# Attention over head pairs: earlier placements into a third buffer, units weighted in twos, an even spread of maxima

**Trace summary.** One profiled execution on the slowest core, in us unless ns is written; L12 is line 12 of the kernel. 1 busy time (PEld: TensorE's weight loads), 2 busy tenths in 40 slices (PEclk: granted clock), 3 DMA queues, 4 the chain that ended last, 5 costly groups with the idle time before them and its releaser, 6 DMA issues. The chain is left out here.

```text
span 658.6 us, 6910 instructions; the slowest of 8 cores (653.2 to 658.6 us)
## 1 busy us (share of the span) xinstructions
PE 565.0 (86%) x2302; PEld 277.2 (42%) x2302; DVE 437.6 (66%) x814; ACT 280.4 (43%) x462; POOL 332.9 (51%) x158
## 2 busy tenths in 40 slices
PE   1757899798799879869987996999998997999885
PEld 0434453343354334324433542444334454544453
DVE  7658579679269647926973792664127768888475
ACT  2545444344334424533442443343443312788621
POOL 9300858759567846855785776676961200000000
PEclk9957999899989979998997999899997899999999
DMA  8092811820740271073017106200000000000000
GB/s 215 36 204 92 190 65 43 188 77 1 168 127 1 49 175 65 0 158 112 1 33 159 65 0 145 48 1 1 1 0 0 1 0 1 0 1 1 1 1 16
DMA packets 15957, 40.27 MB, mean 61 GB/s; under 512 B 3617, under 2 KB 6049, under 8 KB 15922
## 3 DMA queue, kind: packets, MB, share of 16 engines
q1 hardware_dynamic: 15922, 39.83, 24.2%
HBM read 6.20 MB, written 0.26 MB: 10 GB/s over the span
## 5 line engine op out<-in xcount | busy, mean ns | idle before, releaser
L575 POOL TENSOR_TENSOR prob_sum<-prob_sum,probs 128x1024 f32<-128x1024 f32 x92 | 245.2, 2666 | 85.8 <-ACT probs L649 79.7
L649 ACT ACTIVATE probs<-ps_s 128x512 f32<-128x512 f32 x256 | 146.5, 597 | 188.3 <-PE ps_s L829 185.2
L721 DVE TENSOR_REDUCE maxima<-ps_p 128x1 f32<-128x512 f32 x224 | 146.6, 683 | 117.8 <-PE ps_p L868 116.4
L837 PE MATMUL ps_o<-probs,v_tm 128*64 128x512 f32 x512 | 143.2, 639 | 0.0
L868 PE MATMUL ps_p<-k_hi_lo,q_hi_twice 128*128 128x512 f32 x224 | 101.4, 467 | 29.3 <-issue 22.9
L828 PE MATMUL ps_s<-q_hi_twice,k_hi_lo 128*128 128x512 f32 x256 | 115.8, 452 | 6.1 <-DMA q_lo_shift<-shift_fm 3.1
L829 PE MATMUL ps_s<-q_lo_shift,k_hi_one 128*128 128x512 f32 x256 | 104.4, 408 | 0.0
L828 PEld LDWEIGHTS ps_s<-q_hi_twice,k_hi_lo 128*128 128x128 f32 x256 | 50.7, 198 | 85.4 <-ACT probs L649 68.9
L868 PEld LDWEIGHTS ps_p<-k_hi_lo,q_hi_twice 128*128 128x128 f32 x224 | 43.0, 197 | 89.9 <-issue 67.3
L575 POOL TENSOR_TENSOR prob_sum<-probs 128x1024 f32<-128x1024 f32 x16 | 38.8, 2422 | 69.1 <-ACT probs L649 69.1
L1703 POOL TENSOR_TENSOR rest_fm<-h_fm_e,x_fm 128x256 f32<-128x256 f32 x2 | 1.4, 724 | 129.4 <-DVE h_fm_e L1732 129.4
(11 more groups left out here) (274 smaller groups left out, 637.0 us busy)
## 6 DMA issues: line engine op xcount, KB each, us to landing
swapped<-rot SPq DMA_DIRECT2D x30, 256.0 KB, 2.4
q_hi_twice<-swapped SPq DMA_DIRECT2D x28, 256.0 KB, 4.4
k_hi_lo<-rot SPq DMA_DIRECT2D x16, 256.0 KB, 5.9
q_lo_shift<-rot SPq DMA_DIRECT2D x16, 256.0 KB, 7.0
k_hi_lo<-swapped SPq DMA_DIRECT2D x14, 256.0 KB, 5.4
k_hi_one<-swapped SPq DMA_DIRECT2D x14, 256.0 KB, 7.4
q_hi_twice<-q_hi_twice SPq DMA_DIRECT2D x4, 256.0 KB, 4.1
x_tm<-in_x SPq DMA_DIRECT2D x2, 256.0 KB, 2.8
```

Source lines behind the costliest of these rows:

```text
L575: pool.tensor_tensor(prob_sum[c][:], first[:], probs[u % 4][:], ALU.add).then_inc(added, 1)
L649: act.activation(probs[u % 4][:, h], ps_s[:, i % BANKS], ACT.Exp, scale=DH ** -0.5).then_inc(exp_done, 1)
L721: dve.tensor_reduce(maxima[:, c, j:j + 1], ps_p[:, bank], AX.X, ALU.max).then_inc(prep_read[bank], 1)
L837: last = pe.matmul(ps_o[own[h], :], t.v_tm[:, k], probs[u % 4][:, h], start=(k == 0), stop=(k == TT - 1))
```

**Starting point.**

| | before |
|---|---|
| time, median of 3 (range) | 660.88 us (659.29 to 661.57) |
| profiled execution: its time / span of its slowest core | 660.43 us / 658.6 us |
| steps 1 and 2, span 61 to 170 us: TensorE, VectorE, GpSimd busy | 98.6, 85.3, 76.9 of 109 us, clock 0.96 and 0.97 |
| steps 3 to 7, 170 to 445 us: the same | 243.1, 178.7, 188.5 of 275 us, clock 0.94 |
| step 8, 445 to 494 us: the same | 47.8, 14.8, 36.8 of 49 us, clock 1.00 |
| the layers after, 494 to 659 us: TensorE, VectorE busy | 144.7, 118.8 of 165 us |
| copies of high parts (`q_hi_twice`), issue to landing, median | 4.4 us |
| copies of low k (`k_hi_lo<-rot`), the same | 5.9 us |
| one addition of exponentials on GpSimd (L575), mean | 2.67 us |
| one maximum on VectorE (L721), mean | 0.68 us |

**Reference program.**

```python
q = _apply_rope_subspace((c_q @ w_up_q.T).reshape(b, s, H, DH).transpose(0, 2, 1, 3), DR)
k = _apply_rope_subspace((c_kv @ w_up_k.T).reshape(b, s, H, DH).transpose(0, 2, 1, 3), DR)
v = (c_kv @ w_up_v.T).reshape(b, s, H, DH).transpose(0, 2, 1, 3)
scores = jnp.einsum('bhqd,bhkd->bhqk', q, k) * scale
attn = jax.nn.softmax(scores, axis=-1)
out = jnp.einsum('bhqk,bhkd->bhqd', attn, v)
out = out.transpose(0, 2, 1, 3).reshape(b, s, H * DH) @ w_out.T + residual
```

**Modification.** The placements of a pair are split in three. The wide ones (high parts of q and k, low k) go to three buffers instead of two, and for pairs 3 and on are queued ahead of the shift row of the pair before; the rest (low q, and high k beside the row of ones) follows it. The low part of k is computed ahead of that of q, on slot 37 instead of 43 to 45. The maxima of a steady step go by four slots in five from slot 3, and their two halves are merged by a reduce instead of a two-input maximum. TensorE weights two units after each odd unit instead of one after each unit. Sums, outputs and scalings move some slots later. The scratch memory for DMA descriptors is set to 1024.

```diff
-            self.maxima = [0] * 6 + [1, 1, 1] + [1, 1, 2] * 2 + [1, 1, 1] + [1, 1, 0] * 6 + [1, 1, 2, 1, 1]
-            self.maxima += [0] * (3 * UNITS - len(self.maxima))
+            self.maxima = [0] * 3 + [1, 1, 1, 1, 0] * 7 + [1, 1, 1, 1] + [0] * 6
-            self.vector = rope_at(n + 2, (18, 21, 24, 27, 30, 33), (43, 45))
+            self.vector = rope_at(n + 2, (18, 21, 24, 27, 30, 33), (37, 44))
...
-    for o, slot in enumerate(lo):
+    for o, slot in zip((1, 0), lo):
...
-SUMS_AT, OUT_AT = (6, 29), (18, 39)
+SUMS_AT, OUT_AT = (11, 35), (21, 46)
-SCALE_AT = (3, 10)
+SCALE_AT = (4, 12)
+LAST_SCALE_AT = (3, 10)
+AHEAD = 3
+EARLY_FROM = 3
...
-    q_hi_twice = [[sb(f"q_hi_twice{p}{h}", [P, S], F32R) for h in range(2)] for p in range(2)]
-    k_hi_lo = [[sb(f"k_hi_lo{p}{h}", [P, S], F32R) for h in range(2)] for p in range(2)]
+    q_hi_twice = [[sb(f"q_hi_twice{p}{h}", [P, S], F32R) for h in range(2)] for p in range(AHEAD)]
+    k_hi_lo = [[sb(f"k_hi_lo{p}{h}", [P, S], F32R) for h in range(2)] for p in range(AHEAD)]
...
+        def place_wide(m):
+            wide = m % AHEAD
             sp.wait_ge(hi_done, 2 * m + 1)
+            if m >= AHEAD:
+                sp.wait_ge(qk_done, 2 * UNITS * (m - AHEAD + 1))
...
+            sp.wait_ge(lo_done, 2 * m + 1)
+            for h in range(2):
+                sp.dma_start(raw(k_hi_lo[wide][h], other[h]), rot[1][own[h]]).then_inc(lo_placed[h], 16)
+        def place_rest(m):
...
+            sp.wait_ge(lo_done, 2 * (m + 1))
+            if m < 2:
+                sp.wait_ge(const_set, CONSTS)
+            else:
+                sp.wait_ge(qk_done, 2 * UNITS * (m - 1))
...
         for m in range(PAIRS):
+            if 0 < m < EARLY_FROM:
+                place_shift(m - 1)
+            place_wide(m)
+            if m >= EARLY_FROM:
+                place_shift(m - 1)
+            place_rest(m)
...
-            dve.tensor_tensor(shift_tm[:], maxima[:, 0], maxima[:, 1], ALU.max).then_inc(max_done, 1)
+            dve.tensor_reduce(shift_tm[:], maxima[:].rearrange("p c j -> p j c"), AX.X, ALU.max).then_inc(max_done, 1)
...
-                if n >= 0 and u >= 2:
-                    weigh(n, u - 2)
-                elif n > 0:
-                    weigh(n - 1, UNITS - 2 + u)
+                if u % 2 and UNITS * n + u >= 3:
+                    for before in (3, 2):
+                        weigh(*divmod(UNITS * n + u - before, UNITS))
```

More of the change, by code:

```diff
@@ L26 @@
 CORES = 8
+DMA_SCRATCH = 1024
 P = 128
@@ L338, in __init__ @@
             self.turn, self.project = 42, {14: [(0, 0)], 15: [(0, 1)], 17: [(1, 0)], 18: [(1, 1)]}
-            self.vector = rope_at(2, (), (0, 0)) | rope_at(3, (20, 23, 26, 29, 32, 35), (43, 45))
+            self.vector = rope_at(2, (), (0, 0)) | rope_at(3, (20, 23, 26, 29, 32, 35), (40, 44))
             self.act = {0: [("hi", 2, 0)], 1: [("hi", 2, 1)], 5: [("take", 3, 0)], 6: [("take", 3, 1)], 10: [("hi", 3, 0)], 13: [("hi", 3, 1)]}
         else:
-            self.maxima = [0] * 6 + [1, 1, 1] + [1, 1, 2] * 2 + [1, 1, 1] + [1, 1, 0] * 6 + [1, 1, 2, 1, 1]
-            self.maxima += [0] * (3 * UNITS - len(self.maxima))
+            self.maxima = [0] * 3 + [1, 1, 1, 1, 0] * 7 + [1, 1, 1, 1] + [0] * 6
             self.turn, self.project = 42, {11: [(0, 0)], 12: [(0, 1)], 14: [(1, 0)], 15: [(1, 1)]}
-            self.vector = rope_at(n + 2, (18, 21, 24, 27, 30, 33), (43, 45))
+            self.vector = rope_at(n + 2, (18, 21, 24, 27, 30, 33), (37, 44))
             self.act = {4: [("take", n + 2, 0)], 5: [("take", n + 2, 1)], 9: [("hi", n + 2, 0)], 12: [("hi", n + 2, 1)]}
@@ L485, in swap @@
                     sp.dma_start(swapped[o][i:P:2, :], rot[o][1 - i:P:2, :]).then_inc(swapped_in[o], 16)
[L487 to L490, removed]
+        def place_wide(m):
+            wide = m % AHEAD
             sp.wait_ge(hi_done, 2 * m + 1)
-            if m >= 2:
-                sp.wait_ge(qk_done, 2 * UNITS * (m - 1))
-            (q_hi, k_hi), (q_lo, k_lo) = ([x[:].bitcast(F32) for x in xs] for xs in (swapped if m else first_hi, rot))
+            if m >= AHEAD:
+                sp.wait_ge(qk_done, 2 * UNITS * (m - AHEAD + 1))
+            q_hi, k_hi = (x[:].bitcast(F32) for x in (swapped if m else first_hi))
             for h in range(2):
-                sp.dma_start(raw(q_hi_twice[p][h], own[h]), q_hi[own[h]]).then_inc(kept_placed[h], 16)
+                sp.dma_start(raw(q_hi_twice[wide][h], own[h]), q_hi[own[h]]).then_inc(kept_placed[h], 16)
             for h in range(2):
-                sp.dma_start(raw(q_hi_twice[p][h], other[h]), q_hi[own[h]]).then_inc(kept_placed[h], 16)
+                sp.dma_start(raw(q_hi_twice[wide][h], other[h]), q_hi[own[h]]).then_inc(kept_placed[h], 16)
             sp.wait_ge(hi_done, 2 * (m + 1))
@@ L504, in sync @@
                     sp.dma_start(k_halves[h][other[h]].bitcast(F32), k_hi[own[h], 0:QC]).then_inc(half_placed[h], 16)
-                sp.dma_start(raw(k_hi_lo[p][h], own[h]), k_hi[own[h]]).then_inc(kept_placed[h], 16)
+                sp.dma_start(raw(k_hi_lo[wide][h], own[h]), k_hi[own[h]]).then_inc(kept_placed[h], 16)
+            sp.wait_ge(lo_done, 2 * m + 1)
+            for h in range(2):
+                sp.dma_start(raw(k_hi_lo[wide][h], other[h]), rot[1][own[h]]).then_inc(lo_placed[h], 16)
+        def place_rest(m):
+            p = m % 2
+            q_lo, k_hi = rot[0], (swapped if m else first_hi)[1][:].bitcast(F32)
             sp.wait_ge(lo_done, 2 * (m + 1))
@@ L508, in sync @@
                 sp.wait_ge(const_set, CONSTS)
-            for h in range(2):
-                sp.dma_start(raw(k_hi_lo[p][h], other[h]), k_lo[own[h]]).then_inc(lo_placed[h], 16)
+            else:
+                sp.wait_ge(qk_done, 2 * UNITS * (m - 1))
             for h in range(2):
@@ L513, in sync, with place_shift @@
                 sp.dma_start(raw(k_hi_one[p][h], own[h]), k_hi[own[h]]).then_inc(rest_placed[h], 16)
+        def place_shift(m):
+            bank, before = uses["turn", m]
+            sp.wait_ge(prep_read[bank], before + 1)
+            for h in range(2):
+                row = slice(shift_row[h], shift_row[h] + 1)
+                sp.dma_start(raw(q_lo_shift[m % 2][h], row).rearrange("o (t q) -> o t q", t=TT),
+                             shift_fm[h * TT:(h + 1) * TT, :].bitcast(F32)).then_inc(shift_in, 16)
+        later = list(t.w)
+        swap(0)
+        for m in range(PAIRS):
+            if 0 < m < EARLY_FROM:
[4 more added lines that the diff above has]
+            place_rest(m)
             for name in later[(m - 1) * len(later) // WEIGHT_PAIRS:m * len(later) // WEIGHT_PAIRS] if 1 <= m <= WEIGHT_PAIRS else ():
@@ L518, in sync @@
                 swap(m + 1)
[L520 to L525, removed]
+        place_shift(PAIRS - 1)
         sp.wait_ge(shift_in, 32 * PAIRS)
@@ L576, in gpsimd @@
                     for i in range(2):
-                        if n >= 1 - i and u == SCALE_AT[i]:
+                        if n >= 1 - i and u == (LAST_SCALE_AT if n == PAIRS - 1 else SCALE_AT)[i]:
                             scale(2 * n - 1 + i)
@@ L689, in lo @@
         def lo(m, o):
-            dve.wait_ge(hi_done, 2 * m + o + 1)
+            dve.wait_ge(hi_done, 2 * m + 1 + o)
             high = swapped[o][:] if m else first_hi[o][:].bitcast(F32)
@@ L771, in vector @@
                 part(0, o)
-        for o in range(2):
+        for o in (1, 0):
             lo(0, o)
@@ L814, in scores @@
         def scores(n, u, h):
-            p = n % 2
+            p, wide = n % 2, n % AHEAD
             c, k = divmod(u, TT)
@@ L827, in scores @@
             q, keys = slice(c * QC, (c + 1) * QC), slice(k * P, (k + 1) * P)
-            pe.matmul(ps_s[:, bank], k_hi_lo[p][h][:, keys], q_hi_twice[p][h][:, q], start=True, stop=False)
+            pe.matmul(ps_s[:, bank], k_hi_lo[wide][h][:, keys], q_hi_twice[wide][h][:, q], start=True, stop=False)
             pe.matmul(ps_s[:, bank], k_hi_one[p][h][:, keys], q_lo_shift[p][h][:, q], start=False, stop=True).then_inc(qk_done, 1)
@@ L865, in maximum @@
                 pe.wait_ge(lo_placed[h], 16 * (m + 1))
-            p = m % 2
+            wide = m % AHEAD
             bank = free_bank("max", m, j, c)
-            pe.matmul(ps_p[:, bank], q_hi_twice[p][h][:, k * P:(k + 1) * P], k_hi_lo[p][h][:, c * QC:(c + 1) * QC],
+            pe.matmul(ps_p[:, bank], q_hi_twice[wide][h][:, k * P:(k + 1) * P], k_hi_lo[wide][h][:, c * QC:(c + 1) * QC],
                       start=True, stop=True).then_inc(prep_full[bank], 1)
@@ L1912 @@
     from concourse.bass_utils import run_bass_kernel_spmd
-    nc = bacc.Bacc("TRN2", target_bir_lowering=False, num_devices=CORES)
+    nc = bacc.Bacc("TRN2", target_bir_lowering=False, num_devices=CORES, dynamic_dma_scratch_size=DMA_SCRATCH)
     cores = lay_out(inputs)
```

**Estimate beforehand.** TensorE was taken to set the pace in seven of the attention stage's eight pair steps; gains of 37 + 8 + 11 less 10 for VectorE made 46 us, less 2 for small waits: 617 us, between 605 and 634.

**After the run.** Run time went down by 4.7%.

| | before | after |
|---|---|---|
| time, median (range) | 661.23 us (659.29 to 661.57) | 629.67 us (628.81 to 630.19) |
| ratio, 95% interval | 1 | 0.9527 (0.9505 to 0.9549) |
| span of core 7 | 657.7 us | 627.0 us |
| mean granted clock of core 7 | 0.941 | 0.949 |

The change makes the kernel 31.6 us faster. The slowest core of the profiled execution is now core 7, so core 7 of both kernels is compared from here on. The best marker of a step is the turn of a shift row (`shift_fm<-ps_p` on VectorE, slot 42). Cut at the turns, the two kernels compare as follows.

A forecast was written before the change was run, and what follows sets the result against it.

The forecast's parts named there:

- the stop before the first maxima matmul and its clock: Steps three to seven: TensorE's 4.83 us stop and 2.6 us of work lost to the clock both go, 37 us gained.
- the turn: Turn of the shifts, seven steps: a one-input reduce replaces the 2.04 us 128x16 maximum, 7 x 1.2 = 8 us gained.
- weighing two units together: TensorE, seven steps: 8 pairs of changes between scores and weighing dropped a step, 0.2 us each, 11 us gained.
- VectorE and small waits: VectorE's 25 us of work against TensorE's 23 us gives back 5 x 2 = 10 us; new small waits, 2 us.
- the main cause: Steps three to seven: copies of high parts and low k, held behind shift row and last scores, queued earlier; 37 us.
- The term put at nothing: Clock loss from VectorE's lag before the turn: only "perhaps with some clock loss" beside 2 us a step, no size given.
- 5 x 4.8 us: Steps three to seven: TensorE's wait before the first maxima matmul, 4.83 us in [rows 1], taken to go in all five.
- nothing there: Last pair step: no maxima, pace set by exponentials and GpSimd sums, so no gain.
- Steps 1 and 2: First two pair steps: included in the seven-step gains, 1.2 us a step at the turn and 8 x 0.2 us from weighing.
- The feared starving of ScalarE by double weighing: Double weighing exposes 0.8 us of exponential per each of 64 unit pairs, 51 us; with VectorE's lag 668 us; slower: 0.04.

**Why the time came out at 630 and not at 617 us.**

The prediction was 617 us (605 to 634), from four terms: 37 us for the stop before the first maxima matmul and its clock, 8 us for the turn, 11 us for weighing two units together, 12 us back for VectorE and small waits. The direction and the main cause were right; the saving was forecast at 44 us and is 31.6 us. That the time still fell into the range is in part luck, since errors of both signs stood in the sum.

**The main cause, right.** The copies of the high parts and low k stood behind the shift row in the one sync queue, and TensorE stopped for them in each of the steps 3 to 7, for 3.5, 3.5, 5.0, 3.5 and 5.0 us (core 7). Behind these stops its granted clock was at 0.50 (1.2 GHz) for some time: a mean of 0.50 to 0.69 over the 5.5 us behind each. Put ahead of the shift row, the copies land before they are wanted: the first maxima matmul starts 0.23 us after the matmul before it. With the early copies, their third buffer and the earlier low k as the only parts of the change, the kernel took 636.1 us; with the same kernel's copies put back behind the shift row, 658.0 us. So the place in the queue alone is worth 22 us, and the third buffer and the earlier low k without it 3 us. Where the clock falls behind each of these stops, that is what the Trainium skill, page "TensorE: Matmul & The Clock Gate", section "HAM oscillation — how this bites in real kernels", describes: a wait for a copy in every turn of a loop, and the first matmuls behind it at the low clock. The rows agree (0.76 us for the first matmul behind four of the five stops, 0.50 us for one behind a short wait at full clock).

**Steps 3 to 7, term by term.** Core 7, in us. Work at full clock is busy time times granted clock, summed over stretches of half a microsecond.

| | forecast | measured |
|---|---|---|
| stops before the first maxima matmul | 24 gained | 20.4 gained, and one new stop of 1.1 |
| the low clock behind them | 13 gained | 11.9 gained |
| waits for VectorE, for maxima and at the turn | 6 gained, 10 lost | 5.3 lost (11.6 before, 17.0 after) |
| the low clock behind these waits | none counted | 6.8 lost |
| TensorE's work at full clock | 8 gained | 15.2 gained |
| together | 41 gained | 34.4 gained |

**The term put at nothing: the clock behind the waits for VectorE.** The prediction gave back 2 us a step because VectorE had 25 us of work for TensorE's 23 us, "perhaps with some clock loss". As waiting time that was nearly right: all waits for VectorE in a steady step grew from 2.6 to 4.0 us, 1.4 us where 0.8 us were forecast (2 us less the 1.2 us for the turn). But behind the wait of 2.03 us, followed by 1.22 us for the turn, the clock is 0.70 for 5.65 us, 1.7 us of work (5.65 x 0.30), at the start of each of the steps 4 to 7. Before, behind the turn's wait of 1.67 us, it stayed at 1.00. The reason given was also wrong in part, as it compared sums of work: an unbroken 4.1 us of reciprocal and low k on VectorE, with only three banks to hold maxima, stops TensorE. With each maximum taken over half its columns, 10 us less for VectorE in a step, that wait was still 1.75 us; with the reciprocal moved six slots earlier, a wait of 2.53 us stood behind a rotation of 3.06 us instead.

**The stop, "5 x 4.8 us", sized too high.** 4.83 us was read off one step; the five together are 20.4 us, not 24.

**The turn, "7 x 1.2 = 8 us", mostly not there.** The two-input maximum of 128x16 took 2.04 us, the reduce 0.19 us. But TensorE's wait at the turn fell only from 1.67 to 1.22 us in a steady step, as the four maxima ahead of it come late. The gain on the operation became room in VectorE's run, not time.

**Weighing in twos, "7 x 8 x 0.2 = 11 us", right where TensorE sets the pace.** With the units weighted one at a time steps 3 to 6 took 52.4 to 53.4 us instead of 50.6 to 51.1, and step 7 took 48.6 instead of 45.5 us. TensorE's work in steps 3 to 7 was 234.2 us at full clock, against 224.3 us in the changed kernel: 9.9 us for the forecast 8. The other 5.3 us of the 15.2 us lie with the even spread, the one-input merge and the moved sums, for which no such gain was forecast; they were not taken apart. Their net worth in time is nothing: the kernel with the early copies alone took 636.1 us, and the one with everything but double weighing 636.1 us too. In between, TensorE's work in steps 3 to 7 fell by 6.9 us, and what it lost to the low clock rose from 3.4 to 11.0 us. Double weighing brought the rest, 636.1 to 629.7 us (2.6 us by the ratios, whose intervals overlap).

**The last step, "nothing there", wrong.** The reason was that exponentials and GpSimd set its pace, but in the 43 us from the last turn on TensorE was never idle, before or after. From the last turn to the end the changed kernel is 3.7 us shorter than the one before, and weighting singly takes 4.4 us of that back (about 4 and 3 us as means of the eight cores).

**Steps 1 and 2, forecast to gain 5.6 us, wrong.** They lose 7.0 us, and this difference of 12.6 us is as large as the whole miss. In step 2 TensorE waits for exponentials, which stand in order behind ScalarE's wait for VectorE's rotation (5.9 us, and 5.7 before). TensorE's stops there, core 7, before:

```profile
118.94 1.08 PE L851 MATMUL ps_x<-prob_sum,ones 128*64 128x512 f32 x4 [1.69 <-POOL prob_sum L575]
121.50 0.50 PE L828 MATMUL ps_s<-q_hi_twice,k_hi_lo 128*128 128x512 f32 x1 [1.49 <-ACT probs L649]
...
126.59 0.48 PE L868 MATMUL ps_p<-k_hi_lo,q_hi_twice 128*128 128x512 f32 x1 [2.29 <-issue]
```

and after:

```profile
123.93 0.80 PE L851 MATMUL ps_s<-q_hi_twice,k_hi_lo 128*128 128x512 f32 x1 [4.68 <-ACT probs L672]
...
129.06 0.77 PE L891 MATMUL ps_p<-k_hi_lo,q_hi_twice 128*128 128x512 f32 x1 [3.06 <-issue]
```

TensorE's idle time in step 2 rose from 8.9 to 13.7 us, and 4.7 us were lost to the low clock, none before; 3.6 us less work did not make up for it. The granted clock of that step is 0.90 on seven of the eight cores now; before it was 1.00 on core 7 and 0.97 on six others, which took as long. Weighting singly makes the step 3.5 us shorter (65.2 us; its clock 0.95), and step 1 shorter by 1.9 us. The rest of the loss, 2 to 3 us, is there with the third buffer and earlier low k alone (65 to 66 us against 62.9), with either order of the queue. Which of those two does it was not tried.

**The sum.** Steps 3 to 7 fell short by 6.6 us and steps 1 and 2 by 12.6 us; the last step and the later layers gave 3.7 us more than forecast, and 2 us had been kept for small waits: 6.6 + 12.6 - 3.7 - 2 = 13.5 us, the miss of 13 us to within the rounding of the terms. The feared starving of ScalarE by double weighing (668 us) did not come in the steady steps.

**What to carry to other kernels.**

In a queue that issues in program order, put first what the next stage needs first, and give it the buffer that makes this legal: the order was worth 22 us here, the buffer and the earlier low k by themselves 3 us. When a stop is taken away, look next at the engine that feeds the last wait of the loop, and judge it by its longest unbroken run against the buffers in between, not only by its sum of work. A stop can cost twice, once in waiting and once in the clock behind it: here 1.7 to 2.7 us of work were lost behind each stop of 3.5 to 5 us, 1.7 us behind waits of 2.03 and 1.22 us close together, and nothing behind a wait of 1.67 us. So price new waits with the clock behind them. And read a term that repeats from all its steps, not from one.

**What the runs showed of the hardware.**

Operations of VectorE with two inputs in SBUF have no fixed duration. Two of the same line and shape in the changed kernel, core 7, and two of the merge of maxima in the kernel with the early copies alone, core 5:

```profile
62.83 1.23 DVE L710 TENSOR_TENSOR rot<-rot,swapped 128x1024 f32<-128x1024 f32 x1
...
111.15 3.20 DVE L710 TENSOR_TENSOR rot<-rot,swapped 128x1024 f32<-128x1024 f32 x1
```

```profile
168.71 0.16 DVE L777 TENSOR_TENSOR shift_tm<-maxima 128x16 f32<-128x16 f32 x1
219.29 1.84 DVE L777 TENSOR_TENSOR shift_tm<-maxima 128x16 f32<-128x16 f32 x1
```

The short ones ran while GpSimd was adding nothing (its first addition of exponentials is at 69.8 us, and it was idle from 167.1 to 170.4 us in the other kernel), the long ones among its additions. GpSimd in the same two kernels, the first beside low k (321.57 to 324.03 us), the second beside the merge at 219.29:

```profile
313.95 9.00 POOL L598 TENSOR_TENSOR prob_sum<-prob_sum,probs 128x1024 f32<-128x1024 f32 x3
```

```profile
211.93 9.17 POOL L599 TENSOR_TENSOR prob_sum<-prob_sum,probs 128x1024 f32<-128x1024 f32 x3
```

The additions end at 322.95 and 221.10 us, low k 1.1 us after that, about what it takes alone (1.2 us), and the merge (221.13 us) at once. In the kernel with the reciprocal six slots earlier, low k fell into a gap between additions (316.45 to 319.67 us) and took 1.21 us instead of 2.46. Maxima, with one input in PSUM, stay at 0.65 to 0.70 us throughout, and the one-input merge at 0.15 to 0.19 us. The Trainium skill, page "SBUF — State Buffer", section "SBUF: two separate sides", has it that VectorE's operations with two SBUF inputs and GpSimd's take a shared pair of ports as an exclusive lock, and the other blocks. The rows agree, by these times of ending; no run here took GpSimd's additions away. Planning VectorE by the lone durations would have been wrong by up to 2 us an operation, and this is what made the runs between maxima long.
